# The fence between the input rotation and the up/gate matmuls is dropped, and the weight loads may be issued earlier

**Trace summary.** How to read it: one execution, slowest core, us unless ns; L and a number is a source line. 1 busy time by engine, 2 the same in 40 slices (tenths; PEclk the granted TensorE clock), 3 DMA queues, 4 the chain that set the end, 5 groups by cost and what they waited for, 6 DMA issues and landing times.

```text
span 3172.0 us, 28947 instructions; the slowest of 8 cores (3150.4 to 3172.0 us)
## 1 busy us (share of the span) xinstructions
PE 2664.4 (84%) x11068; PEld 1043.7 (33%) x11068; DVE 589.7 (19%) x629; ACT 639.1 (20%) x616; POOL 114.3 (4%) x203
## 2 busy tenths in 40 slices
PE   3999993989899899742299999999999649999970
PEld 1444441222222222210044444444444214444430
DVE  0222220111111111252211111111111230000014
ACT  0000000655556555521000000000000130000010
POOL 1000000000000000000000000000000000000000
PEclk9999996999999999865599999999999879999985
DMA  9348646001010000002444444444444483554426
GB/s 151 75 77 137 111 88 194 5 1 40 1 37 4 1 1 1 1 18 54 159 98 90 96 87 98 88 96 93 91 96 87 113 192 80 120 111 103 106 55 210
DMA packets 120421, 258.76 MB, mean 82 GB/s; under 512 B 34784, under 2 KB 75744, under 8 KB 115168
## 3 DMA queue, kind: packets, MB, share of 16 engines
q0 software_dynamic: 54960, 149.54, 27.6%
q1 hardware_dynamic: 64376, 102.13, 10.1%
q10 hardware_dynamic: 952, 5.24, 0.6%
HBM read 337.19 MB, written 58.72 MB: 125 GB/s over the span
## 4 chain that ended last, share of the span: by engine, by line
PE 78%; DMA 8%; DVE 6%; ACT 4%; issue 2%; another core or an unknown queue 1%; POOL 0%; DVEq 0%; SPq 0%; ACTq 0%; POOLq 0%
PE ps_ug L164 29%; PE ps_y L164 14%; PE ps_ring L164 14%; PE ps_o L404 7%; PE ps_d L400 6%; PE ps_s L164 5%; DMA AR<-scr_f 2%; DMA ARF<-xkvA 2%; DMA ARF<-scr_f 1%; DMA out<-stg_f 1%; ACT AR L456 1%; DMA ARF<-xq 1%; ACT stg_b L456 1%; PE ps_rd L373 1%; PE ps_f L164 1%
## 5 line engine op out<-in xcount | busy, mean ns | idle before, releaser
L164 PE MATMUL ps_ug<-AR,QSB 128*128 128x512 bf16 x2688 | 590.4, 379 | 0.0
L164 PEld LDWEIGHTS ps_ug<-AR,QSB 128*128 128x128 bf16 x2688 | 263.0, 98 | 317.2
L164 PE MATMUL ps_ug<-AR,WBUF 128*128 128x512 bf16 x1408 | 313.7, 381 | 13.2 <-DMA WBUF<-WgateT 13.2
L164 PE MATMUL ps_s<-QSB,AR 128*128 128x512 bf16 x768 | 240.2, 397 | 78.3 <-DMA AR<-scr_vt 46.3
L753 ACT ACTIVATE stg_b<-ps_ug,sgate 128x1024 bf16<-128x1024 f32 x64 | 71.3, 1114 | 826.0 <-PE ps_ug L164 826.0
L164 PE MATMUL ps_y<-ARF,QSB 128*128 128x512 bf16 x1024 | 226.7, 382 | 4.2 <-issue 4.2
L164 PE MATMUL ps_ring<-ARF,AR 128*128 128x512 bf16 x768 | 169.9, 382 | 53.8 <-DMA ARF<-xkvA 53.8
L400 PE MATMUL ps_d<-AR,ones_b 128*1 128x512 bf16 x512 | 198.0, 387 | 11.0 <-DVE rowbuf L418 11.0
L404 PE MATMUL ps_o<-AR 128*128 128x512 bf16 x512 | 204.5, 399 | 0.0
L456 ACT ACTIVATE AR<-ps_s,biasB_sb 128x1024 bf16<-128x1024 f32 x160 | 177.9, 1112 | 115.5 <-PE ps_o L404 115.5
L164 PEld LDWEIGHTS ps_ug<-AR,WBUF 128*128 128x128 bf16 x1408 | 138.4, 98 | 182.1 <-issue 17.8
(11 more groups left out here) (115 smaller groups left out, 1641.1 us busy)
## 6 DMA issues: line engine op xcount, KB each, us to landing
QSB<-WdownT POOLq DMA_DIRECT2D x16, 2048.0 KB, 16.1
QSB<-WupT POOLq DMA_DIRECT2D x42, 512.0 KB, 5.1
QSB<-WgateT POOLq DMA_DIRECT2D x42, 512.0 KB, 7.0
ARF<-xkvB POOLq DMA_DIRECT2D x8, 2048.0 KB, 20.2
scr_f<-QSB SPq DMA_DIRECT2D x64, 256.0 KB, 2.0
WBUF<-WupT POOLq DMA_DIRECT2D x22, 512.0 KB, 5.1
WBUF<-WgateT POOLq DMA_DIRECT2D x22, 512.0 KB, 7.1
ARF<-xkvA POOLq DMA_DIRECT2D x4, 2048.0 KB, 41.2
```

The source lines that it names most:

```text
L164: return pe_.matmul(out_ap, lhsT, rhs, start=start, stop=stop, skip_group_check=True)
```

**Timings so far.**

| what | before |
|---|---|
| time, median of 3 runs | 3168.62 us (3168.1 to 3169.89) |
| time of the profiled execution | 3173.05 us |
| span of the profiled core (core 4) | 3172.0 us |
| spans of the eight cores | 3150.4 to 3172.0 us |
| mean granted TensorE clock of core 4 | 0.920 |
| PE busy | 2664.4 us (84%) |
| DVE / ACT / POOL busy | 589.7 / 639.1 / 114.3 us |
| share of PE in the chain that ended last | 78%, DMA 8% |

**Reference program.**

```python
def ffn(x, SU_ug, SU_dp, Wscale_ug, Wscale_dp, W_up, W_gate, W_down):   # x: [8192, 2048], INTER = 8192
    x = fwht(x * SU_ug) / 64                       # Walsh-Hadamard transform over 2048
    x_up   = x @ W_up.T   * (Wscale_ug[:INTER] * 64)
    x_gate = x @ W_gate.T * (Wscale_ug[INTER:] * 64)
    x = silu(x_gate) * x_up
    x = fwht(x * SU_dp) / 64                       # over 8192
    return x @ W_down.T * (Wscale_dp * 64)

x = layernorm(x + attention(x))
x = layernorm(x + ffn(x))
```

**Modification.** The fence behind step two is made a part of the debug build alone, so all engines go on without it. In its place TensorE waits, in the first chunk, before the matmuls on each `t2` chunk for the VectorE copy that wrote it, and before the second chunk for the last of these copies (whose PSUM tile lies where the second chunk's will). ScalarE waits for the two DMA semaphores `d0` and `d1`, whose stores read the buffers that it writes next. The PSUM tile of 4096 columns is made as two of 2048, and the four subtiles are dealt out so that the first chunk's up tile lies in the half that step two does not use. The GpSimd loads of the first three chunks keep their place in the program, behind its four reads of `scr_f1`, with no wait left ahead of them.

```diff
                 st2_evac = [0, 0]
+                t2_ready = [0] * KC
...
                         st2_evac[sb] = p.inc(
                             dv_.tensor_copy(t2[:, j * T:(j + 1) * T],
                                             ps_f[sb][:, :]), "dv")
+                        t2_ready[j] = st2_evac[sb]
 
         if debug:
             p.w(sy, "dv")
             p.inc(sy.dma_start(dbg["d_t2"][:, :], t2[:, :]), "qs", 16)
-
-        fence()
+            fence()
+
+        st2_last = p.v("dv")
...
-        with nc.psum_tensor("ps_ug", [128, 4096], F32) as ps_ug:
-            PS = [ps_ug[:, i * 1024:(i + 1) * 1024] for i in range(4)]
+        with (nc.psum_tensor("ps_ug_a", [128, 2048], F32) as ps_ug_a,
+              nc.psum_tensor("ps_ug_b", [128, 2048], F32) as ps_ug_b):
+            PS = [ps_ug_a[:, 0:1024], ps_ug_b[:, 0:1024],
+                  ps_ug_a[:, 1024:2048], ps_ug_b[:, 1024:2048]]
...
             wupgate_load(2, 2)
+            p.w(ac_, "d0")
+            p.w(ac_, "d1")
             for c in range(IC):
...
                 p.w(pe_, "dv", pu_free[pb])
+                if c == 1:
+                    p.w(pe_, "dv", st2_last)
                 for kc in range(KC):
+                    if c == 0:
+                        p.w(pe_, "dv", t2_ready[kc])
                     for half in range(2):
```

**Estimate beforehand.** The prediction took TensorE to be bound by DMA where the change acts. The 13.2 us wait removed, less 2.7 us of DMA delay, gave a gain of about 10.5 us: 3158 us, range 3153 to 3168.

**After the run.** The edit hardly moved the run time (-0.18%).

The changed kernel took 3163.57 us (median) against 3169.06 us for the kernel before on the same chip. The ratio is 0.9982 with a 95% interval of 0.9977 to 0.9988: faster by 0.18%, or 5.7 us (3.8 to 7.3), about half of the forecast gain of 10.5 us.

A forecast was written before the change was run, and what follows sets the result against it.

The forecast's parts named there:

- forecast gain of 10.5 us: Whole kernel: 13.2 us of wait removed less 2.7 us of DMA delay, giving 3158 us; faster had chance 0.72.
- the wait behind the fence: Between step two and the first up/gate matmul: TensorE's 13.2 us wait goes whole if the weights land before step two ends.
- nothing behind gives it back: From the first up/gate matmuls on: TensorE is dense at its own pace, so the 13.2 us stay gained.
- the finer waits of TensorE: New waits on t2 in up/gate: cost next to nothing, since step two comes ahead of them in TensorE's order.
- the contention: On the late transfer engines: weights interleaved with the last group's reads and the spill's large packets, 2 to 3 us of delay.
- room on the transfer engines: During the scr_f reads: engines full at 1510 us (share 1.05) but at 0.14 by 1550 us, leaving room for the weights.
- 14 us of traffic for the weights: Weight loads of three chunks: some 14 us of full DMA traffic, judging by a share of 1.05 once issued.
- The strongest way to the other side: Late engines take all 14 us of weights before the last group's reads; TensorE starts no earlier or later, about 3171 us.

**Why the forecast had the direction right and the size at half.**

The main cause of the measured outcome: removing the fence let the weight loads start 80 us earlier, which cut TensorE's wait for the first up/gate weights from 12.5 to 3.9 us (mean of the eight cores), and DMA traffic took 4.7 us of that back by delaying the reads that the input rotation, the step before, waits for. The kernel became 5.7 us faster (ratio 0.9982) and not 13. Direction and mechanism were forecast rightly; that the time lies in the stated range is owed to its width, for the forecast gain of 10.5 us was nearly twice the measured one.

- **That the wait behind the fence was 13.2 us and would be gained whole if nothing stood in the way: right.** With the large spill of activations to DRAM moved into later chunks of up/gate, the kernel took 3158.49 us with the fence and 3145.81 us without, a difference of 13.3 us by the ratios (0.9970 and 0.9928), and the gap went from 11.9 us to none in the traces.
- **That nothing behind gives it back: right.** Up/gate is dense in both kernels from its first matmul on: TensorE is busy for all of 1600 to 2470 us, at a granted clock of 1.00 of full speed, and comes to it from 0.50 in both.
- **That the finer waits of TensorE, on each chunk of the rotated input, cost nothing: right.** The rotation comes ahead of up/gate in TensorE's order, and with the spill moved away the first up matmul ran straight behind it.
- **That the contention costs 2.7 us: this is the term that was mis-sized.** The prediction saw that one or two transfer engines end last and that reads, spill and weights meet there, but counted only a delay of the reads, put at 2 to 3 us with no working. That delay is 4.7 us on the mean core: with the weights held until the reads had landed, the rotation ended 80.3 us behind the first read's issue in place of 85.6. And it took the weights for landed by then. They were not: a wait of 2.4 to 7.1 us stayed, mean 3.9. Together 8.6 us are lost of 12.5, against 2.7 reckoned. The sum by the traces is a gain of 3.9 us; the timed runs, in which the slowest of eight cores counts, gave 5.7.
- **Why it was too small.** Two things were missing. First, a read's packet took 0.42 us beside the weights where it had taken 0.29, at a time when the forecast saw room on the transfer engines. TensorE's wait for the reads of that time, the third of four groups, grew by 3.0 us, the largest part of the 4.7. The reason is open: without the large spill the same weights left the packet at 0.29 us. Second, the two late engines take turns by packets and not by bytes. Before the change 14 packets of 64 KB took 12.4% of 16 engines over 17 us, 2.4 us for each, and each let one small packet of each other queue by; in the changed kernel the first weights had to pass there. With the same spill in 16 transfers of 4 KB for each partition, the changed kernel took 3152.55 us (0.9945) and not 3163, the wait for the last reads fell from 17 to 22 us to about 4, and that for the weights to 2.6. The 14 us of traffic for the weights are a little low as well: 3.1 MB at the 195 GB/s that the kernel before shows once they are issued are 16 us.
- **The strongest way to the other side, that the weights' whole 14 us go ahead of the last reads and the time is 3171,** did not come: the delay of the reads was a third of that.

The profile of before could have told most of this: the share of 0.13 from 1540 us on is as much as two engines, and the packets and megabytes of its DMA view give the 64 KB and the 2.4 us for a packet. What it could not tell is the longer packets of the reads. It also leaves open why two engines fall behind the other 14; no run here bears on that. The Trainium skill, page "DMA: Bandwidth & Descriptors", section "Latency and other measured facts", says that two of the 16 are usually slower than the rest and calls its reason a guess; the share of 0.13 agrees in number, and the traces here do not name the engines.

**What to carry to other kernels.**

Dropping a fence that holds back prefetches gains the whole wait only if the prefetch can land meanwhile: look at what still runs on the last transfer engines at that time, and count packets and their durations by queue, and not bytes alone. Here weights issued 80 us earlier gained no more than weights issued 8 us earlier (0.9982 and 0.9977). A bulk store that nothing needs soon should neither be in flight together with loads that a chain waits for, nor be one transfer with long rows; here moving the spill was worth 9.5 us by itself and 17 us on top of the fence's removal, and splitting it 12 on top of that removal. Two small changes that share a cause should be tried together, for each can hide the other's gain: the fence's removal alone gave 5.7 us and the moved spill alone 9.5, both together 22.8, though the intervals leave the surplus between some 2 and 13 us.

**What the runs showed of the hardware that was not expected.**

- A packet of a plain SBUF to DRAM store is as long as the partition's contiguous run, 64 KB here, and keeps its transfer engine for 2.4 us; packets of 8 KB of the reads take 0.29 us (34 packets, 6.2% of 16 engines over 10 us, with the spill deferred), and 0.42 us beside the weights in the changed kernel.
- The reads of scr_f have a tail on two transfer engines even with no spill at all: with it deferred, the share is still 0.13 from 1540 to 1560 us.
- In each kernel some cores get their first reads 3 to 12 us later than the others; with the spill deferred and no fence one core waited 51.3 us where five waited about 43.
